# Score products of an attention block issued in another order over TensorE's four row groups

**Profile.** The page is one execution under the profiler, slowest core; times in us unless marked ns, Lnnn a source line. Parts: engine busy times, 40 slices in busy tenths (PEclk is TensorE's granted clock), DMA queues, the critical chain, the costliest instruction groups (busy, mean ns, idle before and its releaser), DMA issues.

```text
span 389.5 us, 8309 instructions; the slowest of 8 cores (386.6 to 389.5 us)
## 1 busy us (share of the span) xinstructions
PE 365.7 (94%) x3019; PEld 264.6 (68%) x3019; DVE 300.8 (77%) x834; ACT 246.2 (63%) x431; POOL 182.6 (47%) x229
## 2 busy tenths in 40 slices
PE   4799999799989989999999999999999989999995
PEld 2467777578879846666666666666666555888884
DVE  3689999998996547777779777798676887688884
ACT  3577777654342558767787687776877766445453
POOL 1285664433230746468676886766646301100005
PEclk9999999999999989999999999999999999999999
DMA  6893000000000000000000000000000000000000
GB/s 179 243 306 142 0 3 1 0 2 0 3 1 2 0 0 3 1 2 2 2 3 2 2 2 2 2 2 1 2 3 2 2 0 2 3 2 0 3 0 27
DMA packets 3751, 9.21 MB, mean 24 GB/s; under 512 B 352, under 2 KB 2144, under 8 KB 3456
## 3 DMA queue, kind: packets, MB, share of 16 engines
q1 hardware_dynamic: 3712, 8.70, 7.4%
HBM read 8.43 MB, written 0.26 MB: 22 GB/s over the span
## 4 chain that ended last, share of the span: by engine, by line
PE 67%; DVE 20%; issue 5%; POOL 3%; DMA 2%; ACT 1%; SPq 0%; POOLq 0%; DVEq 0%; ACTq 0%
PE ps L1480 12%; PE ps L1450 9%; PE ps L1545 9%; PE ps L1605 6%; PE ps L1590 5%; PE ps L1309 5%; DVE probs L1092 4%; PE ps L1310 4%; DVE probs L1099 4%; PE ps L1472 3%; DVE fh L1009 2%; DVE stats L342 2%; PE ps L1571 2%; PE ps L411 2%; PE ps L1331 2%
## 5 line engine op out<-in xcount | busy, mean ns | idle before, releaser
L1092 DVE SCALAR_TENSOR_TENSOR probs<-ps,cst 128x1024 f32<-128x1024 f32 x64 | 77.9, 1217 | 31.1 <-PE ps L1480 31.1
L576 POOL TENSOR_TENSOR dense<-dense,cst 128x512 f32<-128x512 f32 x48 | 61.2, 1277 | 61.4 <-ACT dense L846 61.3
L778 ACT ACTIVATE probs<-probs 128x1024 f32<-128x1024 f32 x64 | 67.6, 1056 | 22.5 <-DVE probs L1092 22.5
L1480 PE MATMUL ps<-dense 32*128 32x256 f32 (+1 forms) x512 | 64.9, 527 | 1.5 <-DVE probs L1092 1.1
L1545 PE MATMUL ps<-probs,vx 128*32 128x256 f32 (+1 forms) x1024 | 52.2, 331 | 1.9 <-ACT oT L860 0.9
L1480 PEld LDWEIGHTS ps<-dense 32*128 32x128 f32 x512 | 36.9, 186 | 24.5 <-PE ps L1480 11.2
L1450 PE MATMUL ps<-ax,wqkv 128*128 128x256 f32 x192 | 50.7, 390 | 0.7 <-ACT ax L744 0.7
L1545 PEld LDWEIGHTS ps<-probs,vx 128*32 128x32 f32 x1024 | 27.2, 109 | 27.1 <-issue 6.3
L786 ACT ACTIVATE he<-ps,vec 128x512 f32<-128x512 f32 x32 | 21.9, 687 | 28.0 <-PE ps L1590 28.0
L1099 DVE SCALAR_TENSOR_TENSOR probs<-ps,cst 128x1024 f32<-128x1024 f32 x32 | 38.8, 1213 | 0.1
L1450 PEld LDWEIGHTS ps<-ax,wqkv 128*128 128x128 f32 x192 | 33.3, 191 | 6.7 <-issue 3.0
(11 more groups left out here) (185 smaller groups left out, 730.0 us busy)
## 6 DMA issues: line engine op xcount, KB each, us to landing
w1s<-w_dram SPq DMA_DIRECT2D x1, 2048.0 KB, 13.9
w2s<-w_dram SPq DMA_DIRECT2D x1, 2048.0 KB, 20.1
fh<-ints_dram SPq DMA_DIRECT2D x1, 576.0 KB, 14.1
x<-x_in SPq DMA_DIRECT2D x2, 256.0 KB, 5.5
wts<-weights_in_dram SPq DMA_DIRECT2D x1, 452.0 KB, 6.1
cst<-consts_dram SPq DMA_DIRECT2D x1, 385.5 KB, 6.6
cst<-consts_dram SPq DMA_DIRECT2D x1, 320.0 KB, 6.6
out_dram<-yout SPq DMA_DIRECT2D x1, 256.0 KB, 2.4
```

The source lines that it names most:

```text
L576: pool.tensor_tensor(slots(r), slots(r), cst[:, at:at + T].unsqueeze(1).broadcast_to([P, HALVES, T]), ALU.mult).then_inc(a_qk, 1)
L778: act.activation(p, p, ACT.Exp, scale=SCALE).then_inc(a_pd, 1)
L1092: dve.scalar_tensor_tensor(first_keys(k, pair).rearrange("p (h c) t -> p h (c t)", c=2), ps[:, 2 + 2 * pair:4 + 2 * pair, :].rearrange("p ...
L1480: return pe.matmul(out.rearrange("p (i t) -> p i t", i=2), dense[rows, ring, KEY + j, keys], dense[rows, ring, qs:qs + 2, queries], start= ...
```

**Timings so far.**

| | before |
|---|---|
| median of 3 runs | 391.31 us |
| profiled execution | 391.32 us, span 389.5 us |
| TensorE matmuls (PE) | 365.7 us busy, 94% of the span |
| VectorE (DVE) | 300.8 us, 77% |
| ScalarE (ACT) | 246.2 us, 63% |
| chain that ended last | PE 67%, DVE 20%, issue 5%, POOL 3% |
| in that chain, score products (L1480) | 12% |
| in that chain, the clips (L1092, L1099) | 4% and 4% |

**Reference program.**

```python
Q = jnp.concatenate([Qc, Qr], axis=-1)
K = jnp.concatenate([Kc, Kr], axis=-1)
scores = jnp.einsum('bhqd,bhkd->bhqk', Q, K)
scores = jnp.clip(scores, -80.0, 80.0)
causal = jnp.tril(jnp.ones((S, S), dtype=bool))
scores = jnp.where(causal, scores, -jnp.inf)
weights = jax.nn.softmax(scores / jnp.sqrt(jnp.float32(d_qk)), axis=-1)
attn = jnp.einsum('bhqk,bhkd->bhqd', weights, V)
```

**Patch.** Before, the eight products of every block go out in slots 0, 1, 2, 3, 2, 3, 0, 1. After, blocks with odd `m` go 2, 3, 0, 1, 2, 3, 0, 1, last keys of 2 and 3 ahead, and blocks with even `m` go 0, 1, 2, 3, 0, 3, 1, 2. In even blocks the first count of `a_su` is given by the last-key product of slot 0 rather than of slot 3, and in odd blocks the wait for the last-key banks stands ahead of every product. The counts themselves, VectorE's and ScalarE's work and all shapes are the same.

```diff
-                first_scores(0)
-                last_banks_free(s, m)
-                last_scores(1)
-                first_scores(1)
-                pe.wait_ge(a_su, 2 * k + 1)
-                last_scores(0)
+                if m % 2:
+                    last_banks_free(s, m)
+                    last_keys_of(2)
+                    last_keys_of(3).then_inc(a_su, 1)
+                    first_keys_of(0)
+                    first_keys_of(1).then_inc(a_sd, 1)
+                    first_keys_of(2)
+                    first_keys_of(3).then_inc(a_sd, 1)
+                    pe.wait_ge(a_su, 2 * k + 1)
+                    last_keys_of(0)
+                    last_keys_of(1).then_inc(a_su, 1)
+                else:
+                    first_keys_of(0)
+                    first_keys_of(1).then_inc(a_sd, 1)
+                    first_keys_of(2)
+                    last_banks_free(s, m)
+                    last_keys_of(3)
+                    last_keys_of(0).then_inc(a_su, 1)
+                    first_keys_of(3).then_inc(a_sd, 1)
+                    pe.wait_ge(a_su, 2 * k + 1)
+                    last_keys_of(1)
+                    last_keys_of(2).then_inc(a_su, 1)
```

More of the change, by code:

```diff
@@ L1485, in block_scores, with first_keys_of, last_keys_of @@
                 k = (s - 1) * MACROS + m
[L1486 to L1499, removed]
+                def first_keys_of(q):
+                    return scores(k, q, slice(0, P), slice(0, T), ps[:, 2 + q, :])
+                def last_keys_of(q):
+                    at = T * (1 - q // 2)
+                    return scores(k, q, slice(P, T), slice(P, T), ps[:, 6 + q % 2, at:at + T])
                 pe.wait_ge(a_qk, SIDES * (k // HALVES) + 2 + k % HALVES)
```

**Outcome.** The kernel needs nearly the same time, 0.41% more.

| | before | after |
|---|---|---|
| median of 20 runs each, on the same chip | 391.07 us | 392.52 us |
| ratio, 95% interval | | 1.0041 [1.0029, 1.0052] |
| span of the profiled execution | 389.5 us | 390.4 us |
| first score block to last, an undisturbed core | 181.96 us | 183.33 us |

The range of the prediction, 389.4 to 392.6 us, holds the time; "within 0.2%", which it called the likeliest, does not. One of the 20 runs before took 443.21 us; slow runs like it are left out of every ratio.

The account below looks back on a forecast made before the run. It took TensorE's queue to bound the scores at m=3, m=0 and the start of m=1, then VectorE's clip past m=2. Tile terms 0.33, -0.25 and -0.1 us, put at -0.2 us over 8 tiles, gave 391.1 us, range 389.4 to 392.6.

Parts of the forecast that it names:

- within 0.2%: Whole kernel: the time stays within 0.2% of before, chance 0.39, beside 0.34 for faster and 0.27 for slower.
- Block lengths: Score blocks: odd ones end 0.3 to 0.35 us sooner, even ones about 0.25 us later; odd blocks' clip starts 0.1 us later.
- A count comes no earlier than those ahead of it: TensorE's queue in a score block: the last keys' count comes no earlier than that of the first keys ahead.
- A middle tile: One tile's path: gains 0.33 us at m=3, loses 0.25 at m=0 and 0.1 at m=1, nothing at m=2; zero within 0.1.
- Times eight tiles: Whole kernel: one tile's sum taken over 8 tiles, given as -0.2 us with a spread of 1.5 us.
- The strongest way to the other side: Even blocks: rows overlap better with four slots issued in turn, so nothing is lost there; 1.8 us off, 389.5 us.

**Why the prediction was close for a block and a middle tile, and wrong over the kernel.**

A tile has four score blocks, m=0 to m=3, and the kernel eight tiles; a block has eight products in four slots, each slot in 32 rows of the array. A step is the time from the start of one block to the start of the next.

**The main cause.** The change shortens each score block with odd `m` by 0.39 us and lengthens those with even `m` by 0.35 us at m=0 and 0.26 us at m=2, and the two do not reach the end of the kernel equally. The odd gain arrives at m=3, 0.38 us in each of tiles 2 to 6 and 2.08 us in all; after m=1 TensorE waits for VectorE's clip of the last keys, whose time hangs on the block's start and not on its end, and 0.07 us or less arrives, to be given back at m=2 in the middle tiles. The even loss arrives at m=0 in tiles 2 to 7 (0.30 to 0.36 us each, 2.07 us in all), and at m=2 where the path runs through that block on TensorE: in the first tile and the last three (0.26 to 0.32 us each, 1.13 us in all). A wait that now comes too early in the first tile adds 0.32 us. With the small remainders, -0.07 us, this makes 1.37 us between the first and the last score block, of a difference of 1.45 us between the medians. With the new order in the odd blocks alone the kernel took 390.2 us, ratio 0.9969 [0.9957, 0.9980]; with it in the even blocks alone 395.11 us, ratio 1.0102 [1.0085, 1.0118]: the even order makes the slowdown.

**Block lengths: right in direction, sizes within 0.1 us.** The prediction had the odd block 0.3 to 0.35 us shorter, since the count that its last two products wait for is given early in the queue; it is 0.39 us shorter, 1.57 us. It had the even block 0.25 us longer, since those products wait for a product that stands behind its own slot's first keys; it is 0.35 us longer at m=0, 2.31 us, the wait ending at 1.60 us after the block's start and not at 1.25. VectorE's clip of the odd blocks was to start 0.1 us later and starts 0.02 us later.

Why there is a wait at all: the halves of a bank are written by two slots, so by different row groups. The Trainium skill, "TensorEngine Tiling (Array Packing)", section "Gotcha 1: PSUM Pressure", says that different row tiles cannot access the same PSUM bank simultaneously and that software has to see to it. No run here tried it without the wait.

**A count comes no earlier than those ahead of it: nothing spoke against it.** The prediction took it from the trace of before, where the products of the last keys, half as long as those of the first, were counted when the first keys ahead of them were. With the two products swapped in the even blocks, so that slot 3's first keys stood ahead of the counted one, the count came at 2.12 us and not at 1.60, and the kernel took 400.71 us. The Trainium skill, "TensorE: Matmul & The Clock Gate", section "The mechanism" of Part 3, says that matmuls start and end in program order, with no reordering. The trace agrees, with these two numbers, though a late start of the counted product would give them too.

**A middle tile: right in its sum, in part by luck.** The prediction had a tile gain 0.33 us at m=3, lose 0.25 at m=0 and 0.1 at m=1 (through the later clip), and nothing at m=2: zero within 0.1 us. The third tile took 24.23 us before and 24.22 us after, but as a gain of 0.38 at m=3, a loss of 0.36 at m=0, a gain of 0.07 at m=1 and a loss of 0.08 at m=2. The loss at m=0 was sized 0.11 us too small, and a loss at m=1 that did not come made up for it. With the change in tiles 2 to 5 alone the kernel took 391.31 us, ratio 1.0002 [0.9992, 1.0012].

**Times eight tiles: the step that failed.** The sum took one middle tile for all eight, and with it a loss of nothing at m=2 throughout. The first and the last three are bounded otherwise: there the path runs through the m=2 block on TensorE, in tile 6 since VectorE lacks 0.86 us of statistics between m=1 and m=2, and the four lose 0.51, 0.16, 0.48 and 0.31 us, 1.46 us together. In tile 7 the gain at m=3 shrinks to 0.07 us, in tile 1 to 0.11 us, for the same wait on the clip. The step from m=2 to m=3 was 7.08 us in tile 3 and 6.64 us in tile 6 before the change, and the rows behind the prediction held only one tile. With the change in tiles 1 and 6 to 8 alone the kernel took 394.34 us, ratio 1.0049 [1.0029, 1.0068]. The sum has an error of sign besides: 0.33 - 0.25 - 0.1 is a loss of 0.02 us for a tile and 0.16 us for eight, so the terms give 391.5 us and not 391.1; that too is far from the 1.45 us measured.

**A term that was missing.** In odd blocks the wait for the banks of the last keys moved ahead of the first keys. In the first tile ScalarE's copies out of such a bank end later than the block could start, and the step from its first to its second block grew from 5.15 to 5.47 us. With the old order and this one wait moved, that step was 5.47 us too and all others were as before.

**The strongest way to the other side** was that even blocks would lose nothing, for 389.5 us. They lose 0.35 us each at m=0. Even with the old order back in the even blocks, the gain was 0.94 us from the first block to the last and not 1.8: the steps from m=3 gained 2.09 us, the too early wait of the first tile took 0.32, and 0.73 went at m=0, where TensorE then arrives before VectorE's division has freed the bank (its loads start 0.12 us after the division's end).

**What to carry to other kernels.**

Before a saving inside one repeated stage is multiplied by the number of repeats, read the step from repeat to repeat over the whole run: where the step differs, another engine may bound it, and gains and losses are passed on in unequal shares. In an in-order queue with counts, place a product whose count is waited for as early as possible, keep products of the same rows apart ahead of it, and put a wait ahead of no product that doesn't need it.

**What was not expected of the hardware.**

The same eight score products took 1.57, 1.96, 2.31 or 2.82 us by their order and the place of one wait, at a granted clock of 1.00. Swapping two neighbours in every second block, so that one slot came twice in a row, took the ratio to the kernel before from 1.0041 to 1.0249, some 8 us and more than five times what the change itself cost.
